# The causal mask moves from TensorE products to GpSimd selections and a VectorE mask row

### Which function is being tuned?

```python
q = (x @ w_q).reshape(b, n, HEADS, DIM_HEAD).transpose(0, 2, 1, 3)
k = (x @ w_k).reshape(b, n, HEADS, DIM_HEAD).transpose(0, 2, 1, 3)
gates = sigmoid((x @ w_gate).reshape(b, n, HEADS, EXPERTS).transpose(0, 2, 1, 3))
gm = one_hot(argmax(gates, -1), EXPERTS) * gates
values = einsum('bhne,ehdk,bnd->bhnk', gm, value_experts, x)
sim = einsum('bhid,bhjd->bhij', q * SCALE, k)
sim = where(triu(ones((n, n), bool), 1), finfo(sim.dtype).min, sim)
out = einsum('bhij,bhjk->bhik', softmax(sim), values)
out = einsum('bhne,ehkd,bhnk->bhnd', gm, output_experts, out).sum(axis=1)
```

### Which lines change?

No mask product is left on TensorE. For maxima, VectorE's reduction becomes one instruction that adds a row of the mask to the products (zeros, and in the last 128 columns 0 or -1e30), writes the sum back to PSUM and takes the maximum. For scores, ScalarE takes the exponential of the unmasked block, and GpSimd then sets the probabilities of later keys to 0 in each diagonal block, 128 x 128, in place. Value products wait for that selection. The lower part of the keys of head h + 2 is computed by GpSimd after the selections of head h.

In heads 2 to 6 the order on TensorE has two groups of value products within a head (0 to 2 with 6 and 7 of the head before them, and 3 to 5) in place of single ones between scores. Two of ScalarE's three copies for head h + 2 come ahead of the head's first exponential, and VectorE does all maxima of a head together.

```diff
@@ orders
 HEAD_ORDER = (
+    ("values", (0, 1, 2)), ("max", (0,)), ("score", (0,)), ("max", (1, 2)), ("score", (1,)), ("max", (3,)),
+    ("score", (2,)), ("max", (4,)), ("score", (3,)), ("max", (5,)), ("score", (4,)), ("max", (6,)), ("score", (5,)),
+    ("max", (7,)), ("values", (3, 4, 5)), ("score", (6, 7)), ("row", ()), ("values", (6, 7)),
+)
+NARROW_ORDER = (
     ("max", (0, 1)), ("values", (0, 1, 2)), ("score", (0,)), ("max", (2, 3)), ("score", (1,)), ("values", (3,)),
...
-                    for what, ns in HEAD_ORDER if h else FIRST_ORDER:
+                    for what, ns in HEAD_ORDER if 2 <= h < H - 1 else NARROW_ORDER if h else FIRST_ORDER:
@@ GpSimd
+            def mask_probabilities(h):
+                for n, j in enumerate(KEY_ORDER):
+                    pool.wait_ge(prob_ready, upto(prob_ready, T * h + n + 1))
+                    pool.sem_inc(wait_carried, 1)
+                    diagonal = p_sb[:, h % 2, P_AT[j]:P_AT[j] + 128]
+                    nc.gpsimd.affine_select(diagonal, diagonal, [[1, 128]], ALU.is_ge, 0.0, base=0,
+                                            channel_multiplier=-1).then_inc(prob_masked, 1)
...
-                for h in range(1, H):
-                    lower_keys(h)
+                lower_keys(1)
+                for h in range(H):
+                    pool.wait_ge(k_lo_ready, upto(k_lo_ready, min(h + 2, H)))
+                    mask_probabilities(h)
+                    if h + 2 < H:
+                        pool.wait_ge(prob_masked, upto(prob_masked, T * (h + 1)))
+                        lower_keys(h + 2)
+                pool.wait_ge(prob_masked, upto(prob_masked, T * H))
@@ ScalarE
                     for n, j in enumerate(KEY_ORDER):
+                        if n == 0 and 3 <= h + 2 < H:
+                            upper_parts(h + 2, 0)
+                            upper_parts(h + 2, 1)
...
-                        if n in (1, 3, 5) and 3 <= h + 2 < H:
-                            upper_parts(h + 2, n // 2)
+                        if n == 3 and 3 <= h + 2 < H:
+                            upper_parts(h + 2, 2)
@@ VectorE
-                        v.tensor_reduce(m8[:, h % 2, t:t + 1], max_slot(h, t)[:, 0:128 * (t + 1)], AX.X,
-                                        ALU.max).then_inc(max_ready, 1)
+                        keys_of = max_slot(h, t)[:, 0:128 * (t + 1)]
+                        dve.sem_inc(wait_carried, 1)
+                        v.tensor_tensor_reduce(keys_of, keys_of, causal_row[:, N - 128 * (t + 1):N], 1.0, -3e38, ALU.add,
+                                               ALU.max, m8[:, h % 2, t:t + 1]).then_inc(max_ready, 1)
...
                     if 3 <= h + 1 < H:
-                        maxima(h + 1, range(4))
-                    if h + 1 < H:
+                        maxima(h + 1, range(T))
+                    elif h + 1 < H:
                         upper_queries(h + 1)
                     if h + 2 < H:
                         lower_queries(h + 2)
                     if 3 <= h + 1 < H:
-                        maxima(h + 1, (4, 5))
+                        max_row(h + 1)
...
                     heads_out(h - 1, 0)
                     if 3 <= h + 1 < H:
-                        maxima(h + 1, (6, 7))
-                    if h + 1 < H:
+                        upper_queries(h + 1)
+                    elif h + 1 < H:
                         max_row(h + 1)
                     heads_out(h - 1, 1)
@@ TensorE
-                    for n in ns:
-                        dst, w = max_slot(h, MAX_ORDER[n]), 128 * (MAX_ORDER[n] + 1)
-                        mm(dst[:, w - 128:w], ident_b[:], causal_b[:], start=False, stop=True,
-                           skip_group_check=True).then_inc(max_ps, 1)
...
-                    for n in ns:
-                        j = KEY_ORDER[n]
-                        dst, off = score_slot(j)
-                        mm(dst[:, 128 * j - off:128 * (j + 1) - off], ident_b[:], causal_tb[:], start=False, stop=True,
-                           skip_group_check=True).then_inc(score_ps, 1)
...
-                    pe.wait_ge(prob_ready, upto(prob_ready, T * h + need))
+                    pe.wait_ge(prob_masked, upto(prob_masked, T * h + need))
```

More of the change, by code:

```diff
@@ L174, in adaln_block @@
         prob_ready = sem("prob_ready", T * H)
+        prob_masked = sem("prob_masked", T * H)
         av_ps = sem("av_ps", 2 * H)
@@ L215, in adaln_block @@
         ga_row = sb("ga_row", [128, B, C])
-        ident_b = sb("ident_b", [128, 128], bf16)
-        causal_b, causal_tb = sb("causal_b", [128, 128], bf16), sb("causal_tb", [128, 128], bf16)
+        causal_row = sb("causal_row", [128, N], bf16)
         row_of_b = sb("row_of_b", [H, HP * 128], bf16)
@@ L850, in _ @@
             v.memset(half_sb[:], -0.5)
+            v.memset(causal_row[:, 0:N - 128], 0.0)
             v.memset(ones_sb[:], 1.0)
@@ L883, in _ @@
             keys_values(2)
-            v.tensor_copy(ident_b[:], ident)
             rotated(3)
-            v.tensor_copy(causal_b[:], const("causal"))
+            v.tensor_copy(causal_row[:, N - 128:N], const("causal"))
             rotated_back(0, 2)
-            v.tensor_copy(causal_tb[:], const("causal_t"))
             v.tensor_copy(row_of_b[:].rearrange("h (p i k) -> h p i k", i=2, k=K),
@@ L1029, in max_tile @@
                         to = min(at + 512, w)
-                        mm(dst[:, at:to], q, k_hh[:, h % 3, at:to], start=True, stop=True)
+                        last = mm(dst[:, at:to], q, k_hh[:, h % 3, at:to], start=True, stop=True)
+                    last.then_inc(max_ps, 1)
                 def max_tiles(h, ns):
@@ L1063, in score_tile @@
                         for at, to in spans:
-                            mm(dst[:, at - off:to - off], k[:, j * 128:(j + 1) * 128], q[:, at:to], start=start,
-                               stop=True, skip_group_check=not start)
+                            last = mm(dst[:, at - off:to - off], k[:, j * 128:(j + 1) * 128], q[:, at:to], start=start,
+                                      stop=True, skip_group_check=not start)
+                    last.then_inc(score_ps, 1)
                 def score_tiles(h, ns):
```

### Where does the old version spend its time?

One profiled execution on the slowest core, in us unless ns is written; L12 is line 12 of the kernel. 1 busy time (PEld: TensorE's weight loads), 2 busy tenths in 40 slices (PEclk: granted clock), 3 DMA queues, 4 the chain that ended last, 5 costly groups with the idle time before them and its releaser, 6 DMA issues.

```text
span 1053.8 us, 23079 instructions
## 1 busy us (share of the span) xinstructions
PE 1003.8 (95%) x8640; PEld 709.2 (67%) x8640; DVE 714.3 (68%) x1244; ACT 374.0 (35%) x486; POOL 153.5 (15%) x94
## 2 busy tenths in 40 slices
PE   6499899999999999999999989999999998999997
PEld 4377688875557768886546767888555776887643
DVE  4679856656768966645786886666666897664563
ACT  3252265432043246632114316554202424554100
POOL 2601411000000231110000131110001022110000
PEclk9699999999999999999999999999999999999999
DMA  9300000000200000000020000000011000000000
GB/s 247 109 1 1 2 2 2 3 2 1 100 22 2 1 2 2 2 3 2 0 100 23 1 1 2 2 2 3 1 59 42 1 1 2 2 2 2 2 0 21
DMA packets 15408, 20.46 MB, mean 19 GB/s; under 512 B 1345, under 2 KB 14018, under 8 KB 14658
## 3 DMA queue, kind: packets, MB, share of 16 engines
q1 hardware_dynamic: 15154, 18.54, 5.9%
q10 hardware_dynamic: 144, 0.39, 0.1%
HBM read 14.60 MB, written 4.19 MB: 18 GB/s over the span
## 4 chain that ended last, share of the span: by engine, by line
PE 86%; DVE 4%; issue 4%; ACT 3%; POOL 1%; DMA 1%; DVEq 0%; ACTq 0%; SPq 0%; POOLq 0%
PE PS L1185 21%; PE PS L1064 15%; PE PS L1087 13%; PE PS L1030 7%; PE PS L1112 5%; PE PS L1114 5%; PE PS L1113 5%; PE PS L915 4%; PE PS L1003 3%; PE PS L1037 1%; PE PS L1073 1%; DVE v_sb L761 1%; DVE m L729 1%; POOL v_lo L392 1%; ACT p_sb L559 1%
## 5 line engine op out<-in xcount | busy, mean ns | idle before, releaser
L559 ACT ACTIVATE p_sb<-PS 128x1024 f32<-128x1024 f32 (+7 forms) x256 | 155.3, 648 | 237.2 <-PE PS L1073 236.6
L1185 PE MATMUL PS<-qk,o_w 128*128 128x512 f32 x512 | 229.9, 598 | 0.2 <-DVE o_sb L782 0.2
L729 DVE TENSOR_REDUCE m<-PS 128x1 f32<-128x640 f32 (+7 forms) x256 | 183.6, 748 | 66.1 <-PE PS L1037 65.9
L828 DVE SCALAR_TENSOR_TENSOR qk<-PS,qk 128x1024 f32<-128x1024 f32 x128 | 149.4, 1215 | 38.0 <-PE PS L1159 37.1
L1185 PEld LDWEIGHTS PS<-qk,o_w 128*128 128x128 f32 x512 | 94.3, 191 | 108.1 <-issue 103.1
L1087 PE MATMUL PS<-v_sb,p_sb 128*64 128x65 f32 x4608 | 166.7, 225 | 0.0
L761 DVE COPY_PREDICATED v_sb<-p_sb,PS 128x512 f32<-128x512 uint32 x224 | 153.5, 734 | 12.5 <-PE PS L1114 12.2
L1087 PEld LDWEIGHTS PS<-v_sb,p_sb 128*64 128x64 f32 x4608 | 146.2, 138 | 16.8 <-issue 2.4
L1064 PE MATMUL PS<-q_hl,k_hh 128*128 128x512 f32 (+3 forms) x384 | 126.4, 383 | 9.9 <-DVE v_sb L761 5.6
L404 POOL TENSOR_TENSOR k_l<-qk,k_hh 64x1024 fp32r<-64x1024 f32 x32 | 75.9, 2373 | 234.1 <-PE PS L1073 232.8
L1112 PE MATMUL PS<-v_hi,h_hi 128*128 128x512 f32 x256 | 107.8, 421 | 1.3 <-ACT v_sb L542 1.1
(11 more groups left out here) (145 smaller groups left out, 1031.5 us busy)
## 6 DMA issues: line engine op xcount, KB each, us to landing
v_lo<-v_lower SPq DMA_DIRECT2D x3, 2048.0 KB, 7.8
x_sb<-x SPq DMA_DIRECT2D x4, 512.0 KB, 4.7
qk<-v_exp SPq DMA_DIRECT2D x1, 2048.0 KB, 10.7
o_w<-o_exp SPq DMA_DIRECT2D x4, 512.0 KB, 13.7
v_lower<-v_lo SPq DMA_DIRECT2D x1, 2048.0 KB, 6.2
out<-v_sb SPq DMA_DIRECT2D x4, 512.0 KB, 3.3
qk<-consts SPq DMA_DIRECT2D x1, 640.0 KB, 10.0
q_hm<-mrow SPq DMA_DIRECT2D x32, 4.0 KB
```

Of the source, the lines that this page charges most:

```text
L559: nc.scalar.activation(p_sb[:, h % 2, P_AT[j]:P_AT[j + 1]], src, ACT.Exp, scale=SCALE).then_inc(prob_ready, 1)
L729: v.tensor_reduce(m8[:, h % 2, t:t + 1], max_slot(h, t)[:, 0:128 * (t + 1)], AX.X, ALU.max).then_inc(max_ready, 1)
L828: v.scalar_tensor_tensor(z[:, n % Z_SLOTS, :], bank(4, 2), float(e), oT[:, p % 2, :], ALU.is_equal, ALU.mult).then_inc(z_ready, 1)
L1185: last = mm(bank(i), o_w[:, n, :], z[:, n % Z_SLOTS, i * 512:(i + 1) * 512], start=n == 0, stop=n == HP * E - 1)
```

### How long did it take before?

| | before |
|---|---|
| time, median of 3 | 1055.04 us (1053.67 to 1055.64) |
| the profiled execution's own time | 1055.64 us |
| its span in the profile | 1053.8 us |
| TensorE matmuls, busy | 1003.8 us (95%) |
| VectorE, busy | 714.3 us (68%) |
| ScalarE, busy | 374.0 us (35%) |
| GpSimd, busy | 153.5 us (15%) |
| share of the chain that ended last: TensorE | 86% |

### What did the forecast say?

The prediction took TensorE to bound heads 2 to 6 of each batch. 33 us for mask products, less 13 for new waits, plus 4 for head 1, less 2 for products in waits: 22 us faster, 1033 us, range 1016 to 1052.

### Faster or slower?

The kernel now needs 1.2% less time.

The changed kernel takes 1042.2 us (median of 4, 1041.78 to 1043.54) beside 1055.34 us for the kernel before on the same chip: ratio 0.9884, 95% interval 0.9868 to 0.9899. It is faster by 1.2%, some 13 us. The forecast was 1033 us (1016 to 1052): the way is right, and the gain is about 60% of the 22 us that were expected. The difference is clear of the spread of the runs, but it lies under 2%, the bound under which two kernels are classed as the same here; the forecast gave that class a chance of 0.07.

The account below looks back on a forecast made before the run.

Parts of the forecast that it names:

- What the mask products cost TensorE: Mask products on TensorE: about 0.065 us each, 128 fewer in each of four batches, at most 33 us gained.
- 2 us for products in waits: Taken off the gain for mask products on TensorE that stood in waits anyway: 2 us.
- That VectorE and GpSimd can carry the mask: Per head: VectorE near 10 us, its combined instruction at most 0.1 us dearer; GpSimd 5.2 us, selections 0.35 us each.
- where the time is given back: New TensorE order: scores 2 and 4 wait for exponentials, 0.65 us in each of 20 heads, 13 us lost.
- the forecast's 1.33 us: Before score 2: exponential of score 0, 1026 ns, plus some 0.3 us of signals.
- the 1.0 us that it gave to TensorE's work in between: TensorE's work while score 2 needs the exponential of score 0: about 1.0 us; the same again before score 4.
- The gain of about 1 us in head 1: Head 1 of each batch: two ScalarE copies leave the middle of the exponentials, about 1 us gained, 4 in all.
- The strongest way to be slower: VectorE's combined instruction at half the reduction's rate: about 15 us a head, about 1100 us; slower had chance 0.15.

### Why was the prediction right in direction and too large in size?

The main cause of the measured outcome: the mask products' time was gained, and most of it lost again because a VectorE product of 128 x 4 with both inputs in SBUF was held until GpSimd's subtraction of the lower keys, 2.6 us long, ended. With that subtraction moved to the middle of the next head the kernel took 1020.64 us, and with the reciprocal kept in PSUM, so that the product has one input in SBUF, 1020.87 us, beside 1042.2 us as changed and about 1055 before. The collision cost 21 us: TensorE waited for VectorE's reductions for 27.0 us in the changed kernel, and for 4.3 and 4.4 us with either remedy.

- **What the mask products cost TensorE** was forecast as at most 33 us, by 0.065 us each from the chain of waits, less 2 us for products in waits. This was right: the kernel before, with the mask products left out and nothing put in their place, took 1022.32 us, 32.9 us less than its 1055.26. Here, where TensorE was busy in all 13.80 us of a turn, the work taken from it came back in full, and the 2 us were not lost.
- **That VectorE and GpSimd can carry the mask** was right by their durations. The combined instruction for 1024 columns takes 1232 ns beside 1219 for the reduction, and a selection 299 ns beside an estimate of 350. The forecast put VectorE near 10 us a turn, and it is 9.96 us with the collision gone.
- **The step that failed is where the time is given back.** The forecast was 13 us, 0.65 in each of 20 heads, in waits of scores for exponentials under the new order. No such wait of TensorE's products shows in heads 2 to 6 of batch 0, in the changed kernel or without the collision: with the reciprocal in PSUM a turn takes 12.45 us, and TensorE is busy in 12.35 of it. There the products of score 0 ended at 153.00 and its exponential at 154.07, and TensorE's other work lasted until score 2 began at 154.22. So the forecast's 1.33 us (the exponential and 0.3 of signals) was 1.07, and the 1.0 us that it gave to TensorE's work in between was 1.2. What was given back was larger, 21 us, and elsewhere: 1.1 us in each of the 20 turns (13.57 less 12.45), in waits of TensorE for a reduction that came late. That the forecast came within 9 us is luck: a loss that did not occur stood in for one that was not seen. The range, 1016 to 1052, was wide enough to hold the time without either loss too (1020.6).
- **What was overlooked** is that the change moves GpSimd's subtraction behind the selections of the head, from 0.1 to 1.5 us into the turn, and that VectorE's product for the finished head, which comes 2.2 us into the turn before and after, now starts when most of it is still to run: the product began at 153.00 us of the trace, and the subtraction ran from 152.31 to 154.96. Busy shares gave both engines room, and they had it. The forecast asked how long each engine works, and not which of their instructions can run at the same time.
- **The gain of about 1 us in head 1** of a batch, from ScalarE's copies, does not show. Up to the end of head 1, batch 0 gained 1.7 us as changed, and more, 2.5 us, when only the mask products were left out. Why it gained less is open.
- **The strongest way to be slower**, a combined instruction at half the rate, did not occur (1232 beside 1219 ns).

The trace of the kernel before held the signs. Its product took 0.285 us at the longest instead of 0.165, since it came when the subtraction was about to end, and the two ended together (154.67 and 154.65 us). And VectorE's copy of the upper part of the queries, 0.69 us as a rule, took 2.40 us once in each batch, where it began during the subtraction (start us, us, engine, line):

```profile
128.70 2.38 POOL L404 TENSOR_TENSOR k_l<-qk,k_hh 64x1024 fp32r<-64x1024 f32 x1 [5.13 <-PE PS L1073]
...
129.22 2.40 DVE L749 CAST q_hm<-q_hl 64x1024 fp32r<-64x1024 f32 x1
```

That copy has a single input, in SBUF, so having two of them there is not the only way to be held.

The Trainium skill states the mechanism in "SBUF — State Buffer", section "Who interferes with whom": a VectorE instruction with two SBUF inputs contends with a GpSimd instruction that reads SBUF, and the later of the two is blocked until the first ends. The traces agree: 1.98 us for the product that came second, 0.16 us with one of its inputs in PSUM.

### What carries over to other kernels?

Before moving work to an idle engine, look at what that engine already does and when: the new work moves the old, and on VectorE and GpSimd two instructions with room on paper can exclude each other. Look in the trace for VectorE instructions of one shape whose duration varies and that overlap a long GpSimd one: here a small product took 0.165 to 2.077 us after the change, and a copy 0.675 to 2.411 us already before it. A busy engine may only be standing still. The remedy can be on either side: run the long one while VectorE works from PSUM, or let VectorE take one input from PSUM; each gave 21 us here.

### What did the runs show of the hardware?

- The hold works the other way too. With the lower keys moved, GpSimd's selection met VectorE's subtraction of 1024 columns with two inputs in SBUF in 16 of 256 cases and took 1.1 to 1.37 us instead of 0.29. TensorE shows no wait for a selection in that run.
- GpSimd's subtraction was longer too where it began while VectorE's copy of 1024 columns was running: 2.65 us (152.31, with the copy from 152.02 to 152.71) beside 2.38 with the subtraction moved. No run changed the copy alone.
- VectorE's combined addition and maximum, which reads PSUM and one row in SBUF and writes PSUM, was not held by GpSimd: with the reciprocal in PSUM, one of 640 columns ran inside the subtraction (152.22, with the subtraction from 150.42 to 153.07) and took 0.83 us, and 0.83 us with the subtraction moved away.
- VectorE's busy time fell from 760.0 to 723.8 us when only GpSimd's subtraction was moved: an instruction that is held counts as busy.
- The transfer that carries the row maxima comes late now and then. TensorE waited for it once in the kernel before (0.4 us), twice in the changed one (1.5 us in total) and 4 times with the reciprocal in PSUM (3.5 us); one such turn took 13.46 us there instead of 12.45.
